# Transfers reordered, extrema and masks moved from GpSimd to TensorE and VectorE, and own queries taken from the guided product, in a language-model tower on eight cores

## The edit

Transfers: the guiding vector is loaded as one row, it and `fq` on ScalarE's queue behind the token table; on SyncE's the attention weights come ahead of the projection; the query third of `ffn_qkv` is no longer loaded a second time. The gathers of batches 3 to 7 are spread among GpSimd's later work. The fold of the attention weights is cut in three banks, and the guiding vector is spread to 128 partitions by a matmul after its norm. The own batch's q2 is the guided product's columns, scaled and turned, in place of a product of its own. In round 7 `nd_product(7)` runs into the kv banks, ahead of the guided product of batch 6. The extrema of the first seven batches are reduced ahead of the last batch; the reduce across partitions goes through two matmuls and one VectorE reduce; the classes are bfloat16 and made straight from the comparison.

```diff
 SyncE
             sp.dma_start(ids[:, :], x).then_inc(ids_in, 16)
-            sp.dma_start(guide[:, :], ffn_g.unsqueeze(0).to_broadcast([P, C])).then_inc(g_in, 16)
-            sp.dma_start(fq[:, :, 0:C], ffn_qkv[:, 0:C].rearrange("(k p) n -> p k n", p=P)).then_inc(fq_in, 16)
-            sp.dma_start(aproj_b[:, :, :], attn_proj_bias.rearrange("(k p) n -> p k n", p=P)).then_inc(projb_in, 16)
             sp.dma_start(aqkv[:, :, C:3 * C],
                          attn_qkv_t[:, C:3 * C].rearrange("(k p) n -> p k n", p=P)).then_inc(akv_in, 16)
+            sp.dma_start(aqkv[:, :, 0:C], attn_qkv_t[:, 0:C].rearrange("(k p) n -> p k n", p=P)).then_inc(aq_in, 16)
+            sp.dma_start(aproj_b[:, :, :], attn_proj_bias.rearrange("(k p) n -> p k n", p=P)).then_inc(projb_in, 16)
             sp.wait_ge(const_pool, 4)
-            sp.dma_start(aqkv[:, :, 0:C], attn_qkv_t[:, 0:C].rearrange("(k p) n -> p k n", p=P)).then_inc(aq_in, 16)
...
-            sp.dma_start(fqkv[:, :, :], ffn_qkv.rearrange("(k p) n -> p k n", p=P)).then_inc(fqkv_in, 16)
+            sp.dma_start(fkv[:, :, :], ffn_qkv[:, C:3 * C].rearrange("(k p) n -> p k n", p=P)).then_inc(fkv_in, 16)
 GpSimd
-            for b in range(3, NB):
-                gather(b)
...
+            gather(3)
             add_guided_bias(1)
+            gather(4)
             add_guided_bias(2)
-            second_of_ffn(0)
+            gather(5)
             add_guided_bias(3)
...
+            second_of_ffn(0)
+            gather(6)
+            add_guided_bias(4)
+            gather(7)
             second_of_ffn(1)
-            add_guided_bias(4)
-            second_of_ffn(2)
             add_guided_bias(5)
...
-            pool.wait_ge(ext_ready, 2)
-            nc.gpsimd.partition_all_reduce(exta[:, :], ext[:, :], P, RMAX).then_inc(exta_ready, 1)
 ScalarE
             act.dma_start(tok_t[:, :, :], tok_kernel_t.rearrange("(k p) n -> p k n", p=P)).then_inc(tokt_in, 16)
+            act.dma_start(guide[:, :], ffn_g.unsqueeze(0)).then_inc(g_in, 16)
+            act.dma_start(fq[:, :, 0:C], ffn_qkv[:, 0:C].rearrange("(k p) n -> p k n", p=P)).then_inc(fq_in, 16)
...
+                    act.wait_ge(ln2_scale, 1)
+                    for t in range(T):
+                        nc.scalar.activation(q2[:, t, :], gq[:, 0, t, 0:C], ACT.Copy,
+                                             scale=rs2[:, t:t + 1]).then_inc(q2_made, 1)
 VectorE
...
-            nc.vector.tensor_copy(sim_all[0:REG, 0:NB * T:T], sim_all[0:REG, 1:NB * T:T]).then_inc(reg_fixed, 1)
...
+            before = sim_all[:, 0:(NB - 1) * T]
+            nc.vector.tensor_reduce(ext_part[:, 0:1], before, axis=AX.X, op=ALU.max)
+            nc.vector.tensor_reduce(ext_part[:, 1 + T:2 + T], before, axis=AX.X, op=ALU.min)
...
+            dve.wait_ge(ext_mm, 1)
+            nc.vector.tensor_reduce(exta[:, :], ps[:, 3, 0:2 * P].rearrange("p (e n) -> p e n", e=2), axis=AX.X,
+                                    op=ALU.max).then_inc(exta_ready, 1)
...
-            nc.vector.tensor_scalar(pos[:, :], sim_all[:, 0:T], exta[:, 1:2], thr[:, 1:2], ALU.add,
-                                    ALU.is_gt).then_inc(cls_step, 1)
+            nc.vector.tensor_scalar(above[:, :], sim_all[:, 0:T], exta[:, 1:2], None, ALU.add).then_inc(cls_step, 1)
+            nc.vector.scalar_tensor_tensor(out=thr[:, :], in0=exta[:, 0:1], scalar=exta[:, 1:2], in1=share[:, :],
+                                           op0=ALU.add, op1=ALU.mult).then_inc(cls_step, 1)
+            nc.vector.scalar_tensor_tensor(out=cls[:, 0, :], in0=above[:, :], scalar=thr[:, 0:1], in1=reg_is[:, :],
+                                           op0=ALU.is_gt, op1=ALU.max)
 TensorE
+        FOLDS = ((BK, slice(C, 2 * C)), (BK + 1, slice(2 * C, 3 * C)), (BQ, slice(0, C)))
...
+            pe.wait_ge(g_step, 3)
+            mm(ps[:, BV, 0:C], ones[0:1, :], guide_unit[:, :], start=True, stop=True).then_inc(g_spread, 1)
...
-                if b in (3, 4):
-                    i = b - 3
+                if b == 3:
                     pe.wait_ge(xn2_lo, 1)
-                    pe.wait_ge(fqkv_lo, i + 1)
+                    pe.wait_ge(q2_made, T)
+                    for k in range(KC):
+                        for t in range(T):
+                            ins = nc.tensor.transpose(ps[:, BQ, k * S + t * P:k * S + (t + 1) * P],
+                                                      q2[:, t, k * P:(k + 1) * P], ident[:, :])
+                    ins.then_inc(q2_tr, 1)
...
+                if b == NB - 1:
+                    nd_product(b)
                 guided_by_mix(b - 1)
                 own_batch(b)
...
             keep_warm(WARM_SUM, BL)
-            pe.wait_ge(const_dve, 9)
-            pe.wait_ge(zsum_ready, 1)
-            mm(ps[:, 3, 0:1], ones[:, :], zsum[:, 1:2], start=True, stop=True).then_inc(zall_mm, 1)
+            pe.wait_ge(ext_ready, 2)
+            for i in range(2):
+                ins = mm(ps[:, 3, i * P:(i + 1) * P], ext[:, i:i + 1].to_broadcast([P, P]), ident[:, :],
+                         start=True, stop=True)
+            ins.then_inc(ext_mm, 1)
...
-                    ins = mm(ps[ROW_CLASS:ROW_MAX, 4 + i, t * P:(t + 1) * P], cls[:, 2 * i:2 * i + 2, t],
-                             ident[:, :], start=True, stop=True)
+                    ins = mm(ps[ROW_CLASS:ROW_MAX, 4 + i, t * P:(t + 1) * P], cls[:, i:i + 2, t],
+                             ident_bf[:, :], start=True, stop=True)
```

More of the change, by code:

```diff
@@ L165, in lm_tower @@
         qk_rest = sb("qk_rest", [P, 2 * KC, S])
+        ext_part = sb("ext_part", [P, T + 2])
         ext = sb("ext", [P, 2])
         exta = sb("exta", [P, 2])
[L169 to L172, removed]
+        zsum = sb("zsum", [P, 3])
+        share = sb("share", [P, 1])
+        thr = sb("thr", [P, 1])
+        above = sb("above", [P, T])
+        cls = sb("cls", [P, 3, T], BF16)
         q_st = sb("q_st", [ROWS, FH, NQ], BF16)
@@ L241, in lm_tower, with nd_bank @@
         NLOAD = 2 * len(RUNS)
+        FOLDS = ((BK, slice(C, 2 * C)), (BK + 1, slice(2 * C, 3 * C)), (BQ, slice(0, C)))
+        def nd_bank(b):
+            return BN if b < NB - 1 else BK
         def unit(v):
@@ L437, in save_embeddings, with first_of_qkv, guided_bias @@
                 nc.scalar.activation(emb_t[0][:, b, :], ps[:, BH, 0:S], ACT.Copy).then_inc(emb_hi, 1)
-            save_embeddings(0)
[L440 to L448, removed]
+            def first_of_qkv(i):
+                act.wait_ge(qkvemb_mm, i + 1)
+                nc.scalar.activation(qkv_emb[0][:, FOLDS[i][1]], ps[:, FOLDS[i][0], 0:C],
+                                     ACT.Copy).then_inc(qkvemb_hi, 1)
+            act.wait_ge(gram_mm, 1)
+            nc.scalar.activation(gram[0], ps[:, BD, 0:P], ACT.Copy).then_inc(gram_hi, 1)
+            first_of_qkv(0)
+            first_of_qkv(1)
+            act.wait_ge(g_sum, 1)
+            nc.scalar.activation(guide_nrm[:, :], guide_sum[:, :], ACT.Sqrt).then_inc(g_root, 1)
+            first_of_qkv(2)
+            save_embeddings(0)
+            def guided_bias():
+                act.wait_ge(gqbias_mm, 1)
+                nc.scalar.activation(gq_bias[:, :], ps[:, BV, 0:GW], ACT.Copy).then_inc(gqbias_ready, 1)
             def guided_weights():
                 act.wait_ge(gqemb_mm, 1)
-                nc.scalar.activation(gq_emb[0], ps[:, BV, 0:GW], ACT.Copy).then_inc(gq_hi, 1)
+                nc.scalar.activation(gq_emb[0], ps[:, BX, 0:GW], ACT.Copy).then_inc(gq_hi, 1)
                 save_embeddings(1)
@@ L551, in _ @@
                                              bias=eps_t[:, 0:1]).then_inc(ln2_root, 1)
-                save_q(b)
+                if 0 < b < NB - 1:
+                    save_q(b)
+                if b == 1:
+                    own_batch(b)
                 if 1 <= b < NB - 2:
@@ L661, in _, with second_of_qkv @@
+            def second_of_qkv(i):
+                bank, cols = FOLDS[i]
+                dve.wait_ge(qkvemb_hi, i + 1)
+                nc.vector.tensor_tensor(qkv_emb[1][:, cols], ps[:, bank, 0:C],
+                                        qkv_emb[0][:, cols].bitcast(F32), ALU.subtract).then_inc(qkvemb_lo, 1)
             dve.wait_ge(gram_hi, 1)
-            nc.vector.tensor_tensor(gram[1], ps[:, BH, 0:P], gram[0].bitcast(F32),
+            nc.vector.tensor_tensor(gram[1], ps[:, BD, 0:P], gram[0].bitcast(F32),
@@ new lines, in _, with guide_to_unit @@
+            second_of_qkv(1)
+            def guide_to_unit():
+                dve.wait_ge(g_root, 1)
+                nc.vector.reciprocal(guide_rnrm[:, :], guide_nrm[:, :]).then_inc(g_step, 1)
+                dve.wait_ge(g_step, 2)
+                nc.vector.scalar_tensor_tensor(
+                    out=by_head(guide_unit[:, :]), in0=by_head(guide[:, :]), scalar=1.0 / FH,
+                    in1=guide_rnrm[:, :].unsqueeze(2).to_broadcast([1, FH, FD]),
+                    op0=ALU.mult, op1=ALU.mult).then_inc(g_step, 1)
@@ L671, in second_of_embeddings, with centre_queries @@
```

(107 more changed lines are left out.)

257 lines of the change are left out of this document (121 added, 136 removed).

## The program it belongs to

```python
h = take(embeddings, x) @ project_kernel              # 8 x 256 tokens, 128 -> 256 channels
h = h + linear_attention(layernorm(h))                # 32 heads of 8, relu on q, k and v
# ---- guided attention, 16 heads of 16, on layernorm(h) ----
q, k, v = (x @ W_qkv).reshape(Bx, Nx, 3, H, D)        # split in three
q_pure = q[:, REG:]                                   # REG = 5
q_n  = q_pure / norm(q_pure, axis=-1)
qg_n = q_g / norm(q_g, axis=-1)                       # one guide vector, a row of g_info
sim = (qg_n[None, None] * q_n).sum(-1).mean(-1)
sim = (sim - sim.min()) / (sim.max() - sim.min())     # extrema over all 8 sequences
pos = sim > 0.9
# softmax over the keys of the query's own class (and the 5 register keys), register queries: mean of both
out = masked_attention(q, k, v, pos) @ W_proj + b_proj
h = h + out
```

## Where the time went without the edit

| what | value |
|---|---|
| time, median of 3 runs | 146.99 us |
| the profiled execution: span of its slowest core (core 1) | 143.2 us |
| spans of the eight cores | 134.3 to 143.2 us |
| busy share PE / DVE / ACT / POOL | 82% / 60% / 40% / 32% |
| chain of waits, by engine | PE 46%, DMA 15%, DVE 14%, issue 9% |
| in the chain: `k_st` from `k_image` | 8% of the span |
| in the chain: `guide` from its input | 5% of the span |

### Its profile

The page is one execution under the profiler, slowest core; times in us unless marked ns, Lnnn a source line. Parts: engine busy times, 40 slices in busy tenths (PEclk is TensorE's granted clock), DMA queues, the critical chain, the costliest instruction groups (busy, mean ns, idle before and its releaser), DMA issues.

```text
span 143.2 us, 2615 instructions; the slowest of 8 cores (134.3 to 143.2 us)
## 1 busy us (share of the span) xinstructions
PE 116.9 (82%) x978; PEld 91.9 (64%) x978; DVE 85.6 (60%) x279; ACT 57.3 (40%) x119; POOL 45.1 (32%) x62
## 2 busy tenths in 40 slices
PE   6617996249999969999999998990509999999972
PEld 6414584239799967999988898880506458654441
DVE  1056243053873999999499979862022455993763
ACT  4000240172643745767478665145001001388610
POOL 3887777950370280513066230000010010110000
PEclk9999999757999999999999999999975555899999
DMA  5799962100000000000020319890000000000002
GB/s 62 82 275 307 191 192 66 37 5 0 2 0 5 0 2 2 5 0 0 5 55 18 106 48 146 113 180 5 0 0 0 8 0 0 6 2 1 0 5 76
DMA packets 7173, 7.18 MB, mean 50 GB/s; under 512 B 828, under 2 KB 6296, under 8 KB 7064
## 3 DMA queue, kind: packets, MB, share of 16 engines
q1 hardware_dynamic: 6376, 5.83, 21.7%
q0 software_dynamic: 512, 1.05, 2.5%
q10 hardware_dynamic: 272, 0.13, 0.3%
HBM read 5.91 MB, written 1.05 MB: 49 GB/s over the span
## 4 chain that ended last, share of the span: by engine, by line
PE 46%; DMA 15%; DVE 14%; issue 9%; SPq 5%; another core or an unknown queue 5%; ACT 3%; POOL 0%; DVEq 0%; POOLq 0%
DMA k_st<-k_image 8%; PE ps L1040 6%; DMA guide<-in_ffn_g 5%; PE ps L1068 4%; PE ps L1346 3%; PE ps L1142 3%; PE ps L1357 3%; SPq L281 3%; PE ps L1076 3%; PE ps L1109 3%; PE ps L1319 3%; DMA k_image<-qk_parts 2%; PE ps L1177 2%; PE ps L1083 2%
## 5 line engine op out<-in xcount | busy, mean ns | idle before, releaser
L320 POOL DMA_INDIRECT emb<-in_embeddings,ids x16 | 15.6, 977 | 5.0 <-issue 3.4
L368 POOL TENSOR_TENSOR gq_part<-gq_part,gq_bias 128x544 f32<-128x544 f32 x6 | 8.2, 1361 | 26.6 <-ACT gq_part L479 26.6
L1040 PE MATMUL ps<-ones 128*128 128x128 f32 x58 | 15.5, 400 | 1.3 <-DVE reg_is L624 1.3
L1040 PEld LDWEIGHTS ps<-ones 128*128 128x128 f32 x58 | 12.2, 283 | 4.3 <-issue 2.7
L956 DVE TENSOR_REDUCE mx<-ps 128x2 f32<-128x512 f32 x16 | 10.6, 690 | 5.2 <-PE ps L1310 3.4
L486 ACT ACTIVATE kv<-ps,rs 128x512 f32<-128x512 f32 x16 | 10.6, 685 | 5.5 <-PE ps L1076 3.0
L598 ACT ACTIVATE ex<-ps 128x522 f32<-128x522 f32 x16 | 9.0, 603 | 1.7 <-PE ps L1346 1.6
L1109 PE MATMUL ps<-vk,q_t 128*128 128x144 f32 x64 | 9.2, 286 | 0.0
L1109 PEld LDWEIGHTS ps<-vk,q_t 128*128 128x128 f32 x64 | 8.5, 191 | 0.0
L1076 PE MATMUL ps<-qkv_emb_hi,emb_t_hi 128*128 128x512 f32 x16 | 7.1, 446 | 0.0
L589 ACT ACTIVATE mrow<-ps 8x261 bf16<-8x261 f32 x4 | 1.5, 371 | 14.1 <-PE ps L1336 14.1
(11 more groups left out here) (257 smaller groups left out, 317.9 us busy)
## 6 DMA issues: line engine op xcount, KB each, us to landing
fqkv<-in_ffn_qkv SPq DMA_DIRECT2D x1, 768.0 KB
aqkv<-in_attn_qkv_t SPq DMA_DIRECT2D x1, 512.0 KB
q_image<-qk_parts SPq DMA_DIRECT2D x6, 64.0 KB
k_image<-qk_parts SPq DMA_DIRECT2D x6, 64.0 KB
q_st<-q_image SPq DMA_DIRECT2D x1, 384.0 KB, 6.2
k_st<-k_image SPq DMA_DIRECT2D x1, 384.0 KB, 8.2
aproj_b<-in_attn_proj_bias SPq DMA_DIRECT2D x1, 257.0 KB
fq<-in_ffn_qkv SPq DMA_DIRECT2D x1, 256.0 KB, 8.1
```

Of the source, the lines that this page charges most:

```text
L320: nc.gpsimd.indirect_dma_start(out=emb[:, n, :], out_offset=None, in_=embeddings, in_offset=bass.IndirectOffsetOnAxis(ap=ids[:, n:n + 1].b ...
L368: nc.gpsimd.tensor_tensor(gq_part[:, b % 3, :, :], gq_part[:, b % 3, :, :], gq_bias[:, :].unsqueeze(1).to_broadcast([P, T, GW]), ALU.add). ...
L1040: mm(ps[:, bank, 0:P], ones[:, :], ones[:, :], start=True, stop=True)
```

## Expected

Transfers bound the opening, TensorE the middle batches, a serial chain the end behind the keys. Gains 3 + 1 + 5.5 = 9.5 us take 147.0 to 137.5; half a microsecond off for the clock gives 138.0 us, range 133.5 to 142.5.

## On the chip

The edit saved 7.5% of the run time.

The kernel after takes 135.13 us (median of 4 runs, 134.53 to 135.50) beside 146.81 us: faster by 7.5%, ratio 0.925 with a 95% interval of 0.912 to 0.937. The spans of the profiled execution (135.49 us) are 126.2, 130.2, 133.7, 127.3, 128.7, 126.7, 124.7 and 126.4 us, a median of 127.0 where that of before was 138.3 us. Core 2 is nearly 7 us behind that median and alone sets the time. (Some executions run one die at a lower clock; the intervals leave them out, the plain medians of the experiments don't, so core spans and stages are given beside them.)

A forecast was written before the change was run, and what follows sets the result against it.

The forecast's parts named there:

- The sum: Whole kernel: gains of 3 + 1 + 5.5 = 9.5 us, with half a microsecond then taken off for the half clock.
- the opening: Start to first keys, waiting for transfers: guiding vector behind the tables and attention weights first, counted as 3 us gained.
- the clock: TensorE's half clock from about 105 to 122 us, expected to remain; half a microsecond taken off the gain.
- The serial stretch: Stacked keys' arrival to turned classes: about 3.9 us in place of 9.5, a gain of 5.5 us.
- five steps less two: VectorE's five steps behind the partition reduce, after the keys' arrival; the change was to drop two.
- the unnamed stall: Most of the time up to 28.53 us, releaser not named by the profile; it may end where it ended before.
- The middle: Middle batches, bound by TensorE: 12 matmuls for the second layer's queries (1.42 us) become four transposes (0.44 us), gaining 1.0 us.
- the strongest rival: Opening stall grows as folds and instruction supply meet the same transfers, eats 9 us: 148.5 us; slower by over 1%: 0.03.

## Looking back

### Why the prediction was right, and where its steps were wrong

The forecast was 138.0 us within 133.5 to 142.5, faster with a chance of 0.92; measured were 135.1 us and a ratio of 0.925 (0.912 to 0.937). The direction held, and so did the chief mechanism, that taking the reduce off GpSimd shortens the serial path behind the keys. The sum behind it did not hold term by term.

**The main cause.** The largest single part is the reduce of the extrema across partitions, which stood on GpSimd between the arrival of the stacked keys and the classes. With that reduce alone put back, the kernel took 140.55 us in place of 135.13, and the median of its eight core spans rose from 127.0 to 136.55 us. It cost 2 to 3 us in series (7.6 to 7.9 us from the keys to the classes' copy, where the kernel after needs 4.6 to 5.7), and it left TensorE idle so long that the row maxima behind it ran at 1.2 GHz (18.6 to 20.9 us for them on all cores, 13.6 to 13.8 on seven of eight without it). The rest comes from the opening.

**The step that failed: the clock.** The prediction saw the half clock from 105 to 122 us, and expected it to stay, "half a microsecond off the gain". On seven of eight cores it did not stay: the time from classes to last maximum fell from a median of 18.9 to 13.6 us. It was reasoned that a longer idle before the keys would bring the half clock just as well. That idle is longer (3.1 to 5.1 us, before 3.0 to 4.3) and does bring it: TensorE was at half for some 3 to 7 us behind it, until matmuls without the interruption by GpSimd had run it up again. With 14 unused matmuls in that idle, this spell disappeared on all eight cores and the kernel took 132.3 us. In the kernel before, too, the half clock began within 1.5 us of the keys' arrival on seven of eight cores; only on core 1, which the prediction read, it began at 105.4 us. The long half clock through the maxima needed the second idle stretch too: with that stretch filled by 28 unused matmuls in the kernel before, the maxima took 13.6 us on three cores, 15.1 on two and 18.0 on three, where they had taken 18.3 to 19.3 on seven.

The idle before the keys thus cost a spell at 1.2 GHz, and filling it ended the spell. The Trainium skill, "TensorE: Matmul & The Clock Gate", section "What's actually happening", has the reduced clock as the default that activity releases, and in this spell the traces agree. Another fall stays open: in the profiled execution after, core 2 went to half at about 105 us with TensorE shown busy for 4.00 of 4 us, and three cores did so even with the idle before the keys filled. On the core that set the time the half clock therefore stayed, as the prediction had it (19.3 to 18.5 us for the maxima), but not behind an idle stretch.

**The serial stretch: right in kind, too large in size.** From the keys' arrival to the turned classes 3.9 us were expected in place of 9.5, a gain of 5.5. The copy of the classes comes 4.6 to 5.7 us after the register columns, in place of 9.0 to 9.3: 3.5 to 4.6 us. Counted from the arrival, 0.3 us earlier, that is 5.0 to 6.0 us in place of 3.9. The 3.9 was not itemised; it fits the full clock, and the kernel after is at half there: the two small products took 0.85 us and the five unused matmuls, 1.28 us for their ten passes at the full clock, up to 2.34 us, so that the finished classes waited 1.4 us for them. With the full clock kept up before the keys, the stretch was 3.3 us, or 3.7 from the arrival, a little under what the sum had assumed. VectorE gave nothing: the prediction counts five steps less two, but the chain before has seven instructions in 1.2 us and the kernel after seven in 1.3.

**The opening: counted as 3, and given in two parts.** The slowest core's keys were in 5.1 us earlier (99.9 to 94.7), the rounds between included. The order of transfers and the spread gathers both count: with the old order alone put back 137.2 us (the folds start at 9.9 to 13.5 us in place of 6.1 to 8.3), with the gathers alone 136.8 us, 5.5 and 6.7 us on the median core's span. The prediction named the transfers only, and passed over the gathers. It feared that the unnamed stall would end where it had ended. It had cost the cores very unequally (first keys between 18.8 and 28.5 us), and it vanished (17.4 to 18.2). It goes with the gathers: the chains of four of eight cores hold 4.6 to 7.3 us of it before, those of two cores 7.0 and 7.6 with the gathers alone put back, and none in the kernel after or with the old order of transfers alone. The core that had been fastest gained nothing here: its keys had been in at 91.1 us and are in at 93.3. On the median core the keys are in only 2.5 us earlier (96.0 to 93.5), about the 3 us of the sum.

**The middle: 1.0 us expected, hardly any given.** A round is counted here from the start of one batch's `nd_product` to that of the next. Round 3 did fall from 8.8 to 7.8 us, by the twelve matmuls that became four transposes (no run undid that alone). But round 4 rose from 8.3 to 8.9 us with as many matmuls as before: its chain now goes through VectorE, and TensorE waits 0.3 us for the turned quotients' low part. From `nd_product(1)` to the keys the median core needs 55.9 us in place of 56.0. Round 1 rose from between 10.2 and 13.1 to between 13.2 and 13.9 us. In the median's 2.2 us, a good part is work that changed sides: eight matmuls (two transposes of batch 2's embeddings and six of batch 1's variance product) stood ahead of `nd_product(0)` and stand behind it now, and TensorE waits 1.3 to 1.8 us for VectorE in that round. Putting the splits of the own weights back to where they had been shortened round 1 on the median core by 0.4 us (13.5 to 13.1).

**What stays off the path.** The change's last part, the sums of the last batch in the kv banks and the early extrema, shortens the stretch from `nd_product(6)` to the end of the v product from 13.2 to 12.9 us, in front of a wait of 3.1 to 5.1 us for the keys. No run undid it alone, and by the profile it is worth nothing.

**The sum: close, and partly by luck.** The forecast gain was 9.0 us with the half microsecond for the clock. On the slowest cores the spans fell by 9.5 us, but by other parts: 5.1 up to the keys, where opening and middle were to give 4; 3.6 in the serial stretch, where 5.5 were; and 0.8 in the maxima, where half a microsecond was to be lost. The errors cancelled. The price of the strongest rival was off as well: a stall that eats 9 us in place of giving 3 makes 149.5 us by the prediction's own terms (147.0 + 9 - 1 - 5.5), not 148.5.

### What to carry to other kernels

A short wait in series costs more than its length if TensorE idles in it and a matmul-bound stage follows: 2 to 3 us more of waiting on GpSimd went with another 5 us in the maxima behind it. Read the granted clock of the stage behind every idle stretch, and price the rows of a serial chain at the clock that they will have. On several cores, look at all spans before naming a gain: here seven of eight cores won 5 us that the slowest didn't, and with the weight splits put back the kernel looked 4.6 us faster though its median span was no shorter (127.6 beside 127.0 us).

### What the runs showed of the hardware that was not expected

A GpSimd memset held up VectorE. On core 2 of the kernel after, the timelines of the two engines:

```profile
13.42 3.51 POOL L370 MEMSET k_st<- 4x4096 bf16 x1
```

```profile
14.09 2.86 DVE L750 TENSOR_SCALAR var<-var_raw 128x2 f32<-128x2 f32 x1
17.32 0.17 DVE L755 RECIPROCAL rs<-sd 128x2 f32<-128x2 f32 x1 [0.36 <-ACT sd L484]
```

The instruction on 128x2 numbers ends at 16.95 us, just behind the memset at 16.93; on the seven other cores it also ends 0.03 us behind it, and takes 0.56 to 2.60 us, by when it began. With the gathers put back in front of that memset the same instruction took 0.17 us and the first keys left at 14.3 to 16.8 us, and on cores 5 to 7 the next batch's was held instead, for 2.4 to 3.4 us. The kernel before has that too, behind its opening: 3.06 us on core 4, in its longest round 1. That is what the Trainium skill, "SBUF — State Buffer", section "Who interferes with whom", describes: a VectorE `tensor_scalar` can need the port pair that GpSimd shares, and whoever comes second waits for the whole instruction. The records of core 2 above agree with it to 0.02 us, and the chain of core 2 goes through it. What a memset placed elsewhere would give was not tried.

The gathers went with a slower TensorE that waited for no engine: eight matmuls took 8.2 us on two of eight cores (3.8 on a third, 2.1 on the rest) with them in the opening and 2.04 us without. On core 1, behind the last gather of that stretch (25.8 us) it took until 28.6 us to pass. And the clock fell to half inside a stage where TensorE was shown busy in every stretch, on one of eight cores of the kernel after and on three with the idle before the keys filled. Neither cause is settled by these runs.
